# Row maxima of attention scores taken per half tile of 512 keys, with each half of the score buffer released by itself

### What is the reference?

```python
def attention(x, qkv_w, qkv_b, out_w, out_b):          # x: (8, 1024, 256) f32, 16 heads of 16
    q, k, v = split(x @ qkv_w.T + qkv_b)               # each (8, 16, 1024, 16)
    attn = softmax(q @ k.T / sqrt(16), axis=-1)        # rows of 1024 keys
    return (attn @ v) @ out_w.T + out_b
x = layernorm(x + attention(x, ...))
x = layernorm(x + ffn(x, ...))                         # 8 experts, top 2, and a shared one
```

### Which lines change?

The maximum of a row tile is taken in two instructions of 512 keys. Each is released by its own row product and counts up the semaphore that frees its half of the buffer, so `rows_done` and `rows_free` count halves. After the eighth tile of a head one `tensor_tensor` maximum over 128 x 8 elements joins the halves in the new tile `smax`, and GpSimd reads that.

```diff
--- before.py
+++ after.py
@@ -122,7 +122,9 @@
         ctx_sb = sb("ctx_sb", [P, 2, NT, D])
         o_sb = sb("o_sb", [P, 2, QC])
         rden = sb("rden", [P, 2, 2, 4, 1])
-        rmax = sb("rmax", [P, 2, NT])
+
+        rmax = sb("rmax", [P, 2, NT, NHALF])
+        smax = sb("smax", [P, 2, NT])
         mparts = sb("mparts", [P, 2, 2, NT])
         m_rows = sb("m_rows", [2 * NT, 2, P], F32R)
         zeros = sb("zeros", [P, D])
@@ -165,6 +167,7 @@
         high_in = [sem(f"high_in{i}") for i in range(RING)]
         rows_done = sem("rows_done")
         rows_free = sem("rows_free")
+        max_done = sem("max_done")
         cols_done = sem("cols_done")
         exp_done = sem("exp_done")
         pv_done = sem("pv_done")
@@ -230,7 +233,7 @@
             def load_high(n):
 
                 if n >= RING:
-                    sp.wait_ge(rows_done, NT * (n - RING + 1))
+                    sp.wait_ge(rows_done, NHALF * NT * (n - RING + 1))
                 load(n, HIGH_ROWS, high_in)
 
             def load_low(n):
@@ -332,14 +335,14 @@
                                         bias.broadcast_to([P, NT, HD]), ALU.add).then_inc(v_staged, 1)
 
             def split_max(n):
-                pool.wait_ge(rows_free, NT * (n + 1))
+                pool.wait_ge(max_done, n + 1)
                 if n >= 2:
                     pool.wait_ge(mt_done, n - 1)
                 k = n % 2
-                nc.gpsimd.tensor_tensor(mparts[:, k, HI, :].bitcast(F32R), rmax[:, k, :],
+                nc.gpsimd.tensor_tensor(mparts[:, k, HI, :].bitcast(F32R), smax[:, k, :],
                                         zeros[:, 0:NT], ALU.add).then_inc(m_split, 1)
                 pool.wait_ge(m_split, 2 * n + 1)
-                nc.gpsimd.tensor_tensor(mparts[:, k, LO, :].bitcast(F32R), rmax[:, k, :], mparts[:, k, HI, :],
+                nc.gpsimd.tensor_tensor(mparts[:, k, LO, :].bitcast(F32R), smax[:, k, :], mparts[:, k, HI, :],
                                         ALU.subtract).then_inc(m_split, 1)
 
             for n in range(2):
@@ -467,9 +470,14 @@
             def row_max(i, n, qt):
                 if qt == 0 and n >= 2:
                     dve.wait_ge(m_split, 2 * (n - 1))
-                dve.wait_ge(rows_done, n * NT + qt + 1)
-                nc.vector.tensor_reduce(rmax[:, n % 2, qt:qt + 1], ps_rows[i % 2][:, :], AX.X,
-                                        ALU.max).then_inc(rows_free, 1)
+                for j in range(NHALF):
+                    dve.wait_ge(rows_done, NHALF * (n * NT + qt) + j + 1)
+                    nc.vector.tensor_reduce(rmax[:, n % 2, qt, j:j + 1], ps_rows[i % 2][:, j * MM_N:(j + 1) * MM_N],
+                                            AX.X, ALU.max).then_inc(rows_free, 1)
+                if qt == NT - 1:
+                    dve.wait_ge(rows_free, NHALF * NT * (n + 1))
+                    nc.vector.tensor_tensor(smax[:, n % 2, :], rmax[:, n % 2, :, 0], rmax[:, n % 2, :, 1], ALU.max
+                                            ).then_inc(max_done, 1)
 
             def evac_m(i, n):
                 if n >= 2:
@@ -515,13 +523,15 @@
                                        start=(n == d == 0), stop=(n == 2 and d == DK - 1))
                 return mm
 
-            def free(i):
+            def free(i, j):
 
                 if i < 2:
                     return
                 t = turns[i - 2]
                 if t[0] == "rows":
-                    pe.wait_ge(rows_free, t[1] * NT + t[2] + 1)
+                    pe.wait_ge(rows_free, NHALF * (t[1] * NT + t[2]) + j + 1)
+                    return
+                if j and turns[i][0] == "rows":
                     return
                 if t[1] is not None:
                     pe.wait_ge(m_ev, t[1] + 1)
@@ -532,16 +542,14 @@
 
             def rows(n, qt, j):
                 i = place[("rows", n, qt)]
-                if j == 0:
-                    if qt == 0:
-                        pe.wait_ge(high_in[n % RING], loaded(n))
-                    free(i)
+                if j == qt == 0:
+                    pe.wait_ge(high_in[n % RING], loaded(n))
+                free(i, j)
                 mm = pe.matmul(ps_rows[i % 2][:, j * MM_N:(j + 1) * MM_N],
                                q_r[HIGH_ROWS:HIGH_ROWS + KP, n % RING, qt * P:(qt + 1) * P],
                                k_r[HIGH_ROWS:HIGH_ROWS + KP, n % RING, j * MM_N:(j + 1) * MM_N],
                                start=True, stop=True)
-                if j == NHALF - 1:
-                    mm.then_inc(rows_done, 1)
+                mm.then_inc(rows_done, 1)
 
             def cols(i):
                 n, kt, j = i // (NHALF * NT), i // NHALF % NT, i % NHALF
@@ -568,7 +576,7 @@
 
             def misc(i):
                 _, m, o, chunk = turns[i]
-                free(i)
+                free(i, NHALF - 1)
                 if o is not None:
                     pe.wait_ge(o_ev, o + 1)
                     for j in range(2):
```

### Where does the old version spend its time?

The page is one execution under the profiler, slowest core; times in us unless marked ns, Lnnn a source line. Parts: engine busy times, 40 slices in busy tenths (PEclk is TensorE's granted clock), DMA queues, the critical chain, the costliest instruction groups (busy, mean ns, idle before and its releaser), DMA issues. The chain is left out here.

```text
span 2434.5 us, 59628 instructions
## 1 busy us (share of the span) xinstructions
PE 2359.4 (97%) x19578; PEld 1457.2 (60%) x19578; DVE 1926.3 (79%) x3372; ACT 1656.9 (68%) x3449; POOL 839.2 (34%) x1142
## 2 busy tenths in 40 slices
PE   7999999999999999999999999788999999999997
PEld 4344344344344344344344333567999999999997
DVE  7788988988988988988988996687666666665576
ACT  3778878878877887888878888454355555555455
POOL 1321221221221221221221100452057777777555
PEclk8999999999999999999999999898999999999998
DMA  5454544544544544544544441785534444444565
GB/s 105 75 98 82 100 98 81 104 95 81 106 96 78 105 86 68 91 87 69 89 70 70 88 78 29 242 263 149 135 70 76 74 74 76 76 75 77 140 206 178
DMA packets 183618, 245.69 MB, mean 101 GB/s; under 512 B 48968, under 2 KB 143912, under 8 KB 183344
## 3 DMA queue, kind: packets, MB, share of 16 engines
q1 hardware_dynamic: 157232, 205.88, 39.6%
q0 software_dynamic: 26112, 36.23, 9.2%
HBM read 85.01 MB, written 60.43 MB: 60 GB/s over the span
## 5 line engine op out<-in xcount | busy, mean ns | idle before, releaser
L471 DVE TENSOR_REDUCE rmax<-ps_rows 128x1 f32<-128x1024 f32 x1024 | 1245.7, 1225 | 150.2 <-PE ps_rows L539 127.9
L428 ACT ACTIVATE probs<-ps_cols 128x512 f32<-128x512 f32 x2048 | 1113.5, 597 | 166.0 <-PE ps_cols L553 89.6
L539 PE MATMUL ps_rows<-k_r,q_r 64*128 64x512 f32 x2048 | 753.2, 448 | 4.6 <-DVE rmax L471 2.9
L553 PE MATMUL ps_cols<-q_r,k_r 64*128 64x512 f32 x2048 | 753.9, 447 | 0.1
L564 PE MATMUL ps_o<-probs,v_st 128*32 128x256 f32 x8192 | 654.9, 391 | 0.0
L553 PEld LDWEIGHTS ps_cols<-q_r,k_r 64*128 64x128 f32 x2048 | 305.4, 185 | 403.2 <-ACT probs L428 300.5
L339 POOL TENSOR_TENSOR mparts<-rmax,zeros 128x8 fp32r<-128x8 f32 x128 | 26.2, 205 | 1165.1 <-DVE rmax L471 1165.1
L564 PEld LDWEIGHTS ps_o<-probs,v_st 128*32 128x32 f32 x8192 | 161.3, 108 | 380.1 <-ACT probs L428 264.9
L539 PEld LDWEIGHTS ps_rows<-k_r,q_r 64*128 64x128 f32 x2048 | 305.4, 186 | 20.8 <-DVE rmax L471 17.7
L1114 POOL DMA_INDIRECT sums_rows<-ff_u_out,ff_sum_row x136 | 218.3, 1605 | 72.3 <-POOL ff_sum_row L1107 58.6
L1447 DVE TENSOR_TENSOR ff_hid<-ff_hid,ff_ps_u 128x352 f32<-128x352 f32 x200 | 104.2, 521 | 150.9 <-PE ff_ps_u L1606 150.6
(11 more groups left out here) (244 smaller groups left out, 3531.6 us busy)
## 6 DMA issues: line engine op xcount, KB each, us to landing
q_r<-parts SPq DMA_DIRECT2D x768, 64.0 KB, 2.3
k_r<-parts SPq DMA_DIRECT2D x768, 64.0 KB, 2.4
ff_s_in<-sums_rows SPq DMA_DIRECT2D x64, 256.0 KB, 2.9
sums_rows<-zeros SPq DMA_DIRECT2D x66, 128.0 KB, 2.1
ctx_d<-ctx_sb SPq DMA_DIRECT2D x8, 1024.0 KB, 5.1
ff_c_in<-ctx_d SPq DMA_DIRECT2D x64, 128.0 KB, 3.0
ff_x_in<-in_x SPq DMA_DIRECT2D x64, 128.0 KB, 2.8
x_rows<-ff_x SPq DMA_DIRECT2D x64, 128.0 KB, 2.5
```

The costliest lines, as they stand in the source:

```text
L428: nc.scalar.activation(probs[:, g % PROBS, j * MM_N:(j + 1) * MM_N], ps_cols[i % BANKS][:, :], ACT.Exp, scale=SCALE).then_inc(exp_done, 1)
L471: nc.vector.tensor_reduce(rmax[:, n % 2, qt:qt + 1], ps_rows[i % 2][:, :], AX.X, ALU.max).then_inc(rows_free, 1)
L539: mm = pe.matmul(ps_rows[i % 2][:, j * MM_N:(j + 1) * MM_N], q_r[HIGH_ROWS:HIGH_ROWS + KP, n % RING, qt * P:(qt + 1) * P], k_r[HIGH_ROWS:H ...
L553: pe.matmul(ps_cols[i % BANKS][:, :], k_r[0:KP, n % RING, kt * P:(kt + 1) * P], q_r[0:KP, n % RING, j * MM_N:(j + 1) * MM_N], start=True, ...
```

### How fast was the old version?

| what | before |
|---|---|
| time, median of 3 executions | 2435.68 us (2435.35 to 2441.14) |
| the profiled execution: time / span | 2436.21 us / 2434.5 us |
| TensorE (PE) busy | 2359.4 us, 97% |
| VectorE (DVE) busy | 1926.3 us, 79% |
| ScalarE (ACT) busy | 1656.9 us, 68% |
| GpSimd (POOL) busy | 839.2 us, 34% |
| row maxima on DVE (L471) | 1024 of 1225 ns, 1245.7 us; DVE idle before them 150.2 us, of which 127.9 until the row product (L539) |
| row products on PE (L539) | 2048 of 448 ns; idle before them 4.6 us |
| exponentials on ACT (L428) | 2048 of 597 ns, 1113.5 us; idle before them 166.0 us |

### Faster or slower?

The edit hardly moved the run time (-0.39%).

The changed kernel takes 2426.4 us (median of 7 executions, 2422.26 to 2429.14) against 2435.6 us before: ratio 0.9961, 95% interval 0.9951 to 0.9971, or 9.2 us less. The prediction was 2428 us.

What follows compares the result with a forecast made beforehand. The prediction took TensorE to set attention's pace, with VectorE limiting the heads without a chunk after the change: 40 heads x 0.2 us = 8 us less than 2435.6, so 2428 us, 8 times in 10 between 2419 and 2446.

Steps and rivals of the forecast that it cites:

- TensorE sets the pace though VectorE's maxima lie end to end: Attention stage: VectorE's maxima, 1.245 us apart but 1.135 back to back, only follow TensorE's tile each 1.23 us.
- A half costs 0.60 us: VectorE in attention: a maximum over half a tile costs about 0.60 us, 1.20 a tile, under TensorE's 1.23.
- The 0.37 us vanish and TensorE then needs 10.4 us a head: Heads without a chunk: the row product's 0.37 us wait after the misc turn vanishes, leaving 10.4 us by TensorE.
- VectorE then holds such a head at 10.55 us: Heads without a chunk: VectorE's 9.6 + 0.25 + 0.7 us limits them, so they win 0.2 us, not 0.37.
- Heads with a chunk have nothing to win or lose: The 88 heads with a projection chunk: VectorE's 10.55 us stays under their 11.79, so nothing to win.
- The start comes half a tile (0.33 us) earlier: Row maxima in attention: the change starts each maximum half a tile, 0.33 us, earlier.
- The other side: Attention heads: short maxima don't overlap, a half costs 0.69 us, a head 12.0, time about 2500 us; slower given 0.18.

### Why was the prediction right, and where its steps missed?

**The main cause.** TensorE sets the pace of attention (a tile each 1.23 us) and loses time to VectorE at one place: behind the misc turn (the turn in which a score buffer serves the transposes) of a head without a projection chunk its row product waited 0.37 us for the buffer whose maximum was still being taken. The change ends all but 0.06 us of that wait. With VectorE's work on the maxima cut by 538 us, a run that shows what TensorE needs by itself, only the step behind the misc turn is shorter than before: 1.60 us before, 1.29 with the change, 1.23 with half of the keys. Such a head went from 10.75 to 10.47 us, 38 of them 10.7 us in all, and the kernel from 2435.6 to 2426.4 us.

**It takes both parts.** With the maximum split but started late and the buffer released whole, such a head takes 10.86 us and the kernel 2443.3. With the release by halves added it is 10.63 us (2433.9 us), with the early start added instead 10.63 us (2434.4 us), with both about 10.45 us (2426.4 us). The split itself costs 0.11 us a head, each part wins 0.2, and only both together bring first and second half in time, but for 0.06 us. (These lengths are medians; by mean the changed kernel has 10.47.)

**TensorE sets the pace though VectorE's maxima lie end to end: right.** That was read from two long maxima back to back, 1.135 us apart, against 1.245 in the stream. With a maximum over half the keys only, 538 us of VectorE work went and the kernel became only 12.4 us shorter; heads with a chunk stayed at 11.78 us.

**A half costs 0.60 us: right, 0.598.** The Trainium skill, in "Perfetto Trace Analysis", section "Optimizing Scalar/DVE Operations", has VectorE pay some 125 ns per instruction on PSUM, and says that the acknowledging half of the profiled latency overlaps with the next instruction. The overlap is here: duration 0.682 us, spacing 0.598. The price is lower here: one more instruction costs 2 x 0.598 - 1.135 = 0.06 us, about half of the 0.125, and the measurement decides.

**The 0.37 us vanish and TensorE then needs 10.4 us a head: right.** TensorE's own need is 10.39 us, measured with half of the keys.

**VectorE then holds such a head at 10.55 us: the mechanism was right, the size off.** With the joining maximum left out, the head falls from 10.45 to TensorE's 10.39 us, so with it VectorE sets the length. End to end VectorE needs 10.41 us: the join takes 0.19 us instead of 0.25, copy, reciprocal and product 0.65 instead of 0.70, the halves 9.57 instead of 9.6. So such a head won 0.28 us and not 0.20, which gives 38 x 0.28 = 10.7 us instead of 8.

**Heads with a chunk have nothing to win or lose: missed by a little.** They became 0.025 us longer, 2.1 us in 84. By median they are 11.77 us in the kernel before, 11.79 in both kernels whose two short maxima wait for the second row product, and 11.80 in all four whose first short maximum starts early. For chunks of queries and keys, 0.017 us of this lies among the chunk's own six products: from the misc turn's first transpose to the next column product it is 1.866 us before, 1.870 with the late start and 1.883 with the early one. These products touch neither `rows_done` nor `rows_free`, so it isn't the price of TensorE's added counting. VectorE's short maxima run beside them; what makes them slower is open.

**The start comes half a tile (0.33 us) earlier: mis-sized.** The second product starts 0.33 us after the first but ends 0.23 after it, so the early start is worth 0.23 us. This carried no weight in the sum, since both parts were there, but it is why the early start isn't enough alone: with it the whole buffer is free 1.61 us after the start of the second product, and TensorE wants its first half after 1.37 us.

**The other side didn't come.** Had two short maxima not overlapped, each would have cost its full 0.68 us and by the prediction's sum the kernel would have taken about 2500 us.

That the total came so near (2428 against 2426.4) is in part luck. Two errors went against each other: 2.7 us too little gain in the heads without a chunk, 2.1 us of loss in the others not seen. In the profiled pair, 11.2 us apart, the first four heads end 2.1 us later, of which about 1.05 us come from TensorE's first products, and 4.7 us are won behind attention, of which some 4.5 us go with a clock granted at 1.2 GHz for 13.4 us less. Nothing that the change touches comes into these last two; the rest of the 2.1 us is open.

### What carries over to other kernels?

An engine whose instructions lie end to end may only be following: compare their spacing in the stream with the spacing of two that had to run back to back. When a buffer is split to shorten a wait, work out for each half when it is free and when it is wanted; starting early and freeing early are two different gains, and here each alone left a wait of about 0.25 us, at the second half or at the first. A half is wanted when its weights load, and not only when its product starts. And count the turns at which the wait exists: 0.37 us in 40 heads of 128 was all there was to win. When two profiles differ where nothing was changed, compare the granted clock there before calling it a gain.

### What did the runs show of the hardware?

- Two row products that start 0.33 us apart end 0.23 us apart (the first lasts 0.49 us, the second 0.39, by the modelled ends). VectorE's starts bear the ends out: where it isn't behind, a maximum starts 0.07 us (median) after the end of the first product, and in the kernel whose maxima leave out half of the keys it starts 0.07 us after the end of the second.
- Taking a maximum of 1024 elements on PSUM as two of 512 costs 0.06 us per tile while VectorE works end to end (2 x 0.598 against 1.135 us).
- In the changed kernel's profile the first projection products started 0.43 us apart up to 16.9 us, against up to 14.8 us before, and 0.23 us apart from then on. The profile's slices show a granted clock of 1.00 there, but the trace has no record of the clock ahead of 17.11 us and 14.84 us, which are the moments at which the products get faster; in all eight profiles the two agree within 0.2 us. So the 1.00 ahead of the first record isn't a measurement, and a spacing of nearly twice as much speaks for the lower of the two levels there. This puts the next product 1.05 us later (19.75 against 18.70 us), half of the 2.1 us by which the first heads are late.
